# Graph network, second layer: the order of the SP queue's index, factor, window and end transfers

## The diff under test

In `refill(i)`, which runs while TensorE is in group i - 1, every step now starts with its index load. The factors of the last step are no longer waited for and loaded at the end of `refill(i)`, but in the first step of the next call, behind that step's index load. The window load for group i + 1 moves from behind `refill(i)` into its third step, and the store of the end of group i - 3 from behind the last step's factors into the fifth step. The last group's last factors are loaded after the last `refill`.

```diff
-            def refill(i, end, store):
+            def refill(i, first, end, store, more):
                 for j in range(STEPS):
                     sp.wait_ge(L1.rows_used, ONE + STEPS * (i - 1) + j + 1)
                     load_indices(1, i, j)
-                    if j:
+                    if not (first and j == 0):
                         sp.wait_ge(P_out, ONE + STEPS * (i - 1) + j)
-                        load_factors(i, j - 1)
+                        if j:
+                            load_factors(i, j - 1)
+                        else:
+                            load_factors(i - 1, STEPS - 1)
                     if j == 1 and end:
                         load_end(i - 2)
-                sp.wait_ge(P_out, ONE + STEPS * i)
-                load_factors(i, STEPS - 1)
-                if store:
-                    store_end(i - 3)
-
-            refill(1, False, False)
-            load_window(2)
-            refill(2, True, False)
-            load_window(3)
+                    if j == 2 and more:
+                        load_window(i + 1)
+                    if j == 4 and store:
+                        store_end(i - 3)
+
+            refill(1, True, False, False, True)
+            refill(2, False, True, False, True)
             with sp.Fori(3, G - 1) as i:
-                refill(i, True, True)
-                load_window(i + 1)
-            refill(G - 1, True, True)
+                refill(i, False, True, True, True)
+            refill(G - 1, False, True, True, False)
+            sp.wait_ge(P_out, ONE + STEPS * (G - 1))
+            load_factors(G - 1, STEPS - 1)
```

## What the kernel has to compute

```python
e = jnp.concatenate([h[src], h[dst]], axis=-1)
e = jax.nn.relu(e @ Wm1 + bm1) @ Wm2 + bm2
e = e * drop_mask
m = jax.ops.segment_sum(e, dst, num_segments=n)
z = jnp.concatenate([h, m], axis=-1)
h_new = jax.nn.relu(z @ Wu1 + bu1) @ Wu2 + bu2
...
x = _layernorm(x + h_new, axis=-1)
```

## The kernel as it stood

| what | value |
|---|---|
| median of three runs | 8354.23 us |
| the profiled execution's own time, and its span | 8357.62 us, 8355.9 us |
| PE busy | 6806.4 us (81%) |
| POOL busy | 5918.6 us (71%) |
| DVE, ACT busy | 45%, 41% |
| gathers, L667 | 6175, 947 ns mean of one, 5845.1 us |
| factors to `pre`, issue to landing | 240 KB, 2.5 us |
| window or end rows to `h_all`, issue to landing | 48 KB, 1.8 us |
| chain that ended last | PE 38%, POOL 30%, issue 14%, DMA 9%, SPq 8% |

### Its profile

One profiled execution on the slowest core, in us unless ns is written; L12 is line 12 of the kernel. 1 busy time (PEld: TensorE's weight loads), 2 busy tenths in 40 slices (PEclk: granted clock), 3 DMA queues, 4 the chain that ended last, 5 costly groups with the idle time before them and its releaser, 6 DMA issues.

```text
span 8355.9 us, 200244 instructions
## 1 busy us (share of the span) xinstructions
PE 6806.4 (81%) x67998; PEld 6534.1 (78%) x67998; DVE 3767.8 (45%) x9009; ACT 3410.6 (41%) x6092; POOL 5918.6 (71%) x6267
## 2 busy tenths in 40 slices
PE   7777799999999877777677777777777777777777
PEld 7666689999999877777677777777777777777777
DVE  2799977667777544444422222222222222222222
ACT  3577766666666544444322222222222222222222
POOL 7777777777777777776376666666666666666666
PEclk9999999999999887887688888888888888888888
DMA  5433345555555444444333333223323332233332
GB/s 149 128 102 102 94 137 152 151 151 152 151 151 152 136 123 124 123 124 111 103 80 77 77 77 77 76 76 77 77 76 77 77 77 76 76 76 77 77 77 69
DMA packets 804246, 866.85 MB, mean 104 GB/s; under 512 B 425580, under 2 KB 701708, under 8 KB 804208
## 3 DMA queue, kind: packets, MB, share of 16 engines
q0 software_dynamic: 200000, 307.60, 15.3%
q1 hardware_dynamic: 433646, 361.06, 15.0%
q10 hardware_dynamic: 170562, 197.71, 8.4%
HBM read 673.25 MB, written 192.45 MB: 104 GB/s over the span
## 4 chain that ended last, share of the span: by engine, by line
PE 38%; POOL 30%; issue 14%; DMA 9%; SPq 8%; DVE 1%; POOLq 0%; ACT 0%; DVEq 0%; ACTq 0%
POOL grows L667 29%; PE ps L978 11%; PE ps L986 8%; PE ps L976 7%; PE ps L823 7%; SPq L543 6%; DMA h_all<-h_rows 3%; DMA grows<-source_rows,idx 3%; PE ps L815 2%; DMA idx<-in_src 2%; DVE hm L1645 1%; POOL x_all L650 1%; DMA s_ch<-sums 1%; PE ps L958 1%; SPq L562 1%
## 5 line engine op out<-in xcount | busy, mean ns | idle before, releaser
L667 POOL DMA_INDIRECT grows<-source_rows,idx x6175 | 5845.1, 947 | 2381.0 <-issue 1806.1
L823 PE MATMUL ps<-hm,onehot 128*128 128x97 f32 (+1 forms) x12500 | 1701.7, 285 | 241.7 <-ACT hm L1219 241.3
L1178 ACT COPY onehotT<-ps 128x640 bf16<-128x640 bf16 x1252 | 857.4, 685 | 2320.8 <-PE ps L815 2305.1
L823 PEld LDWEIGHTS ps<-hm,onehot 128*128 128x128 f32 x12500 | 1567.5, 200 | 260.3 <-ACT hm L1219 258.0
L1645 DVE TENSOR_TENSOR hm<-ps,pre 128x480 f32<-128x480 f32 x625 | 411.2, 658 | 2859.3 <-PE ps L986 2859.3
L978 PE MATMUL ps<-ident,grows 128*96 128x128 f32 x6250 | 1442.3, 317 | 0.0
L976 PE MATMUL ps<-onehotT,win 128*96 128x128 bf16 x9375 | 1156.6, 238 | 6.8 <-DMA grows<-source_rows,idx 6.0
L1571 DVE TENSOR_TENSOR onehot<-ps,rel 128x640 f32<-128x640 f32 x1254 | 1030.6, 822 | 198.6 <-PE ps L823 149.1
L1148 ACT ACTIVATE heT<-ps,cols 96x640 f32<-96x640 f32 x1251 | 962.1, 789 | 188.9 <-DVE ea L1518 165.2
L976 PEld LDWEIGHTS ps<-onehotT,win 128*96 128x96 bf16 x9375 | 1002.2, 139 | 12.6 <-issue 6.5
L978 PEld LDWEIGHTS ps<-ident,grows 128*96 128x96 f32 x6250 | 895.3, 187 | 0.0
(11 more groups left out here) (188 smaller groups left out, 7081.5 us busy)
## 6 DMA issues: line engine op xcount, KB each, us to landing
pre<-gathered_queue ACTq DMA_DIRECT2D x625, 240.0 KB
pre<-in_edge_attr SPq DMA_DIRECT2D x625, 240.0 KB, 2.5
gathered_queue<-grows SPq DMA_DIRECT2D x610, 240.0 KB
grows<-source_rows,idx POOLq DMA_INDIRECT x6175
idx<-in_src SPq DMA_DIRECT2D x1235, 2.5 KB
eas<-in_edge_attr ACTq DMA_DIRECT2D x251, 50.0 KB
h_all<-h_rows SPq DMA_DIRECT2D x250, 48.0 KB, 1.8
source_rows<-u_st SPq DMA_DIRECT2D x40, 234.4 KB
```

What stands on the lines that cost most here:

```text
L667: pool.indirect_dma_start(out=grows[:, j, t * C:(t + 1) * C], out_offset=None, in_=srows[k], in_offset=bass.IndirectOffsetOnAxis(ap=idx[:, ...
L823: last = nc.tensor.matmul(ps[:, 6, 0:WIDTH[k]], onehot[:, j, t * P:(t + 1) * P], hm[:, j, t, 0:WIDTH[k]], start=False, stop=(j == STEPS - ...
L1178: nc.scalar.copy(onehotT[:, j, :], flat_b[:, 2 * bank * BANK:2 * bank * BANK + ST * P]).then_inc(s.T_copied, 1)
```

## Expected

POOL's gathers were taken as the bound: first at 4086.4, 3125 of 1.248 us ending at 7986.4, about 4 us for landing and last X1, then 15.4 us, giving 8006 us, range 7996 to 8040.

## On the chip

Change in run time: -4.2%.

The changed kernel takes 8009.08 us (median of four runs, 8007.16 to 8009.98) against 8355.9 us for the kernel before on the same occasion (8353.39 to 8359.32): a ratio of 0.9584, 95% interval 0.9568 to 0.9601. The forecast was 8006 us in a range of 7996 to 8040. The profiled execution took 8007.16 us, with a span of 8005.4 us.

The account below looks back on a forecast made before the run.

Parts of the forecast that it names:

- The stall and its cause: End of each layer-two group: end store and window load each read their base first, so TensorE stands 7.36 us.
- The waits don't add up: Per layer-two group: only POOL's idle 2.9 us comes off; TensorE's other 4.5 us turn into short waits for gathers.
- POOL as the new bound: Layer-two group: POOL's 25 gathers of 1.248 us take 31.2 us, against TensorE's 26.7 us without its stall.
- why POOL stood idle: Group end in layer two: next index load stands behind end store and window load, so POOL idles 2.96 us.
- The clock and the slack: TensorE in layer two: 26.7 us a group, first 7.1 us at clock 0.67; slack makes a lower clock cost nothing.
- The sum: Layer two to the end: gathers from 4086.4 to 7986.4, about 4 us landing and last X1, 15.4 us after: 8006 us.
- The other side: SP queue in layer two: base reads inside steps delay end rows or factors, 34.5 us a group, about 8400 us; slower: 0.02.

## Review

### Why the prediction was right in its time, and wrong in one cause

**The stall and its cause.** The prediction read the end of a group as a chain made by the SP queue: last factors, then the end store and the window load, each behind a read of its address (the base) from DRAM, and TensorE standing 7.4 us for the window. That was right, and it is the main cause of the gain: with the window issued early, TensorE no longer stands for it, and a group falls from 34.1 us to the 31.2 us of POOL's gathers. With the window load alone moved to the third step, the kernel took 8005.3 us, against 8358.5 us for the kernel before, measured beside it, and 8009.1 us with the whole change. With the end store alone moved out of the chain, the wait for the window shrank from 7.5 to 4.7 us and the kernel took 8013.2 us.

**The waits don't add up.** The prediction took off only POOL's idle time, 2.9 us of each group, and let TensorE's other 4.5 us turn into short waits for gathers. After the change POOL waits for no index in layer two, and TensorE waits 550.4 us for gathered rows in 408 pieces, about 4.4 us a group. Whoever had booked TensorE's 7.4 us on 125 groups would have forecast 920 us of gain; 347 us came.

**POOL as the new bound.** 25 gathers of 1.248 us make 31.2 us a group; the profile after shows 802 gathers in 1000 us, one in 1.247 us. With only three of the five gathers of each step, and TensorE still working on all five tiles, the kernel fell to 7153.6 us and TensorE was busy 1000 of 1000 us; so in the changed kernel the number of gathers sets the time. The Trainium skill, in "Perfetto Trace Analysis", "DMA Instruction — SWDGE (GPSIMD)", says that such an instruction's profiled end is the end of descriptor generation, not of the movement. This trace agrees: in one step the row of the last gather ends at 5307.96 us and the profile has TensorE wait for the gathered rows until 5310.38, 2.4 us later, with the one-hot copy that it also needs over at 5309.05.

**The step that failed: why POOL stood idle.** The prediction put POOL's 2.96 us down to the next index load standing behind both base reads, and counted the earlier indices among what makes the waits go. The index was late in that way: in the kernel before it goes out at 5053.30 us, right behind the window at 5052.29 (the second row merges two index loads).

```profile
5052.29 0.33 SPq L548 DMA_DIRECT2D h_all<-h_rows  x1
5053.30 6.33 SPq L445 DMA_DIRECT2D idx<-in_src  x2
```

But that was not what kept POOL back over a group. With the index load put ahead across the group end and the window left late, the kernel took 8359.3 us (ratio 1.0001), and POOL's wait of 3.2 us moved to the second step: POOL was paced by TensorE, which has to free the slots. With the window load moved and the index order left as it was, POOL waited for no index and the kernel took 8005.3 us. The new index order brought nothing by itself and was not needed. The sum was untouched by this, since the wait went either way.

**The clock and the slack.** TensorE's work per group was put at 26.7 us, part of it at a granted clock of 0.67. After the change it is busy 854.8 of 1000 us at a granted clock of 0.95, again 26.7 us of 31.2. Why its busy time stayed the same while its mean granted clock rose from 0.85 to 0.95 is left open. The clock did not reach the time, as forecast: POOL, which sets the pace, waited for no slot. TensorE's work at full clock is 24.5 us a group, seen when the gathers were cut and the granted clock was 1.00.

**The sum.** Predicted: layer two's first gather at 4086.4, its gathers over at 7986.4, 4 us for landing and the last `X1` (TensorE's matmuls on the gathered rows), 15.4 us behind it, 8006 us. Measured in the profile: 4084.6, 7986.1 with the last gather's end, the last `X1` over at 7990.0, span 8005.4. Every term held within 2 us. That the total came within 3 us of the measured 8009.1 us is in part luck. The sum ends at the span, and the device time is 1.8 us longer (8007.16 us for the span of 8005.4), for which it had no term. And where layer two starts varies by more than the miss: its first gather came between 4080.9 and 4091.4 us in the profiles of six kernels that do the same up to there. The part that the change acts on, from the first gather to the end of the span, was put at 3919.6 us and took 3920.8.

**The other side.** The prediction's strongest way to a slower kernel was that base reads inside the steps would hold up end rows or factors until the queue fell behind. They take 2.9 to 3.1 us each, no longer than before, within steps of 6.2 us on average. Behind its first wait of 10.1 us for a window, at the start of layer two, TensorE waited only 1.0 us in all for end rows or windows; even at TensorE's own pace of 4.9 us a step, in the kernel with three gathers of five, the queue kept up.

### What to carry to other kernels

When two engines both show idle time at the same place, compare each one's own work per period: the saving is the period less the larger of the two, not the sum of the stalls, and the engine that is only held back by a full buffer will wait somewhere else if its own input is hurried. In an in-order queue, a transfer whose address is read from DRAM first costs the read for everything behind it; put it where its result is needed latest, and issue what somebody waits for at once without such a read before it. A stall that is only cut, here from 7.5 to 4.7 us, can yield the whole gain, once the next bound is reached.

### What the runs showed of the hardware

An indirect gather of 128 rows of 384 bytes held POOL for 0.944 us (median), with 0.30 us behind each, and this pace was nearly the same under two loads: 399 gathers in 500 us (one in 1.253 us) with the DMA engines 55% busy in layer one, 802 in 1000 us (1.247 us) with them 33% busy in layer two. A read of one base from DRAM into a register of the SP queue took 2.7 to 3.1 us from the transfer ahead to the transfer behind it, more than the 1.8 us in which the 48 KB that it addressed landed; without a base read between them, the index load followed the end load at 0.6 us and the end store at 1.0 us. TensorE with short gaps (550.4 us in 408 of them, the longest 3.1 us) was granted 0.93 to 0.95 of its full clock on average, with one gap of 4.7 us in each group 0.91, with one of over 7 us 0.85, and without gaps 1.00.
